# Stack copies with the two batches in turn, and a new instruction order on all engines

### What does this kernel compute?

```python
def attention(x, c):                      # x, c: (64, 128, 256)
    q, k = rope(heads(Wq @ x + bq)), rope(heads(Wk @ c + bk))
    v = heads(Wv @ c + bv)                # 8 heads of 16 channels
    p = softmax(q @ k.T / sqrt(16), axis=-1)
    return Wo @ merge(p @ v) + bo

x = x + tanh(g_xattn) * attention(layernorm(x), ctx)
h = square(relu(layernorm(x) @ W_fc.T))   # 256 -> 1024
y = h @ W_proj.T                          # 1024 -> 256
mem, count = 0, 0
for _ in range(5):
    mem = 0.9 * mem + y - (mem > 1)
    count += (mem > 1)
x = x + tanh(g_ffn) * count / 5
```

### What does the change do?

```diff
@@ SCHEDULE
-    "q": [45], "k": [50], "v": [51], "max": [55, 62, 72, 83, 89, 91, 100, 101], "turn_max": [103],
-    "score": [58, 61, 67, 80, 82, 85, 90, 98], "v_product": [69, 83, 108, 108], "wo": [105],
-    "turn": [64], "fc": [80, 89, 96, 100], "proj": [102, 103, 108, 108, 114, 123, 124, 126],
-    "q_out": [22], "k_out": [22], "v_out": [29], "ctx_high": [60], "xn_high": [59],
-    "exp": [29, 29, 39, 42, 45, 50, 53, 79], "u_out": [53, 87], "attn": [80], "xh": [35],
-    "relu": [50, 53, 61, 74], "square": [50, 61, 73, 83], "high": [52, 71, 80, 84], "y_out": [40],
-    "ctx_low": [52], "rs1": [34], "scaled": [21], "rope": [33], "gated": [52], "x2": [62],
-    "rs2": [19], "low": [46, 58, 58, 68], "stats1": [40], "norm1": [48], "xn_low": [61],
-    "turned": [2, 12], "take_max": [8, 14, 36, 41, 42, 46, 50, 52], "max_parts": [55],
-    "recip": [24], "stats2": [0], "norm2": [11], "xl": [24], "count": [43, 49, 54, 56, 59, 61],
-    "load_x": [12], "load_ctx": [23], "load_residual": [20], "stack": [43, 45], "stack_max": [47],
-    "move_sums": [3], "move_v": [28], "put_sums": [36], "spread_sums": [39], "store": [56],
-    "high_qk": [45], "low_qk": [34],
+    "q": [40], "k": [40], "v": [45], "max": [48, 57, 64, 69, 74, 83, 94, 96], "turn_max": [99],
+    "score": [46, 56, 62, 66, 70, 72, 78, 80], "v_product": [68, 72, 107, 108], "wo": [101],
+    "turn": [62], "fc": [71, 79, 84, 94], "proj": [96, 96, 100, 102, 102, 109, 113, 122],
+    "q_out": [5], "k_out": [8], "v_out": [8], "ctx_high": [61], "xn_high": [40],
+    "exp": [10, 12, 15, 18, 23, 24, 27, 61], "u_out": [57, 71], "attn": [63], "xh": [18],
+    "relu": [27, 33, 44, 56], "square": [32, 38, 54, 67], "high": [35, 40, 57, 67], "y_out": [15],
+    "ctx_low": [68], "rs1": [27], "scaled": [13], "rope": [14], "gated": [61], "x2": [68],
+    "rs2": [11], "low": [32, 37, 65, 70], "stats1": [32], "norm1": [51], "xn_low": [59],
+    "turned": [9, 10], "take_max": [10, 12, 12, 32, 40, 46, 52, 54], "max_parts": [58],
+    "recip": [19], "stats2": [6], "norm2": [7], "xl": [16], "count": [28, 35, 37, 42, 42, 57],
+    "load_x": [17], "load_ctx": [17], "load_residual": [60], "stack": [22], "stack_max": [30],
+    "move_sums": [6], "move_v": [8], "put_sums": [21], "spread_sums": [21], "store": [53],
+    "high_qk": [23], "low_qk": [27],
@@ sync engine
-            def stack_parts(u, b):
+            def stack_parts(u):
                 wait(sp, lo_qk_done, u.count(1, 1))
                 wait(sp, score_mm, u.count(PAIRS, -PAIRS))
-                cols = slice(b * T, (b + 1) * T)
                 for n, (qp, kp) in enumerate(zip(Q_PARTS, K_PARTS)):
-                    first = HALF * b + n
-                    sp.dma_start(stack[u.par][first:HALF * b + KROWS:3, :, :, :].bitcast(F32),
-                                 parts[:, qp:kp + 3:2 + kp - qp, cols].bitcast(F32)
-                                 ).then_inc(stacked[u.par], 16)
+                    for b in range(NB):
+                        first = HALF * b + n
+                        sp.dma_start(stack[u.par][first:HALF * b + KROWS:3, :, :, :].bitcast(F32),
+                                     parts[:, qp:kp + 3:2 + kp - qp, b * T:(b + 1) * T].bitcast(F32)
+                                     ).then_inc(stacked[u.par], 16)
...
-                    for b in range(NB):
-                        if u := due(at, s, 2, "stack", b):
-                            stack_parts(u, b)
+                    if u := due(at, s, 2, "stack"):
+                        stack_parts(u)
```

### What did one profiled run look like?

One profiled execution on the slowest core, in us unless ns is written; L12 is line 12 of the kernel. 1 busy time (PEld: TensorE's weight loads), 2 busy tenths in 40 slices (PEclk: granted clock), 3 DMA queues, 4 the chain that ended last, 5 costly groups with the idle time before them and its releaser, 6 DMA issues.

```text
span 1067.0 us, 21329 instructions
## 1 busy us (share of the span) xinstructions
PE 921.7 (86%) x7874; PEld 716.7 (67%) x7874; DVE 738.7 (69%) x1132; ACT 676.6 (63%) x995; POOL 626.2 (59%) x457
## 2 busy tenths in 40 slices
PE   1376799999999999989999999999989999898996
PEld 1243477777667777766777777767777777666776
DVE  5566557876777777677777777677777777765633
ACT  2143467776666676666767767576667677665763
POOL 4333366665667665566676657576666566663343
PEclk9656689999999999899999999899999999988999
DMA  5626665655666665466666655466666556566120
GB/s 159 96 52 109 107 102 86 106 102 102 108 121 113 96 104 99 94 105 121 112 117 98 105 102 110 90 120 117 117 103 99 100 101 112 105 102 93 43 52 20
DMA packets 123478, 106.72 MB, mean 100 GB/s; under 512 B 22000, under 2 KB 123120, under 8 KB 123376
## 3 DMA queue, kind: packets, MB, share of 16 engines
q1 hardware_dynamic: 123376, 105.37, 55.7%
HBM read 36.11 MB, written 8.91 MB: 42 GB/s over the span
## 4 chain that ended last, share of the span: by engine, by line
PE 56%; DMA 23%; DVE 7%; SPq 7%; issue 4%; ACT 2%; POOL 1%; POOLq 0%; DVEq 0%; ACTq 0%
DMA stack<-mparts 18%; PE score_banks L785 11%; PE y_bank L840 11%; PE gb L826 9%; PE ga L826 9%; PE max_banks L771 7%; PE u_bank L802 6%; SPq L334 5%; DMA stack<-parts 4%; DVE cnt L596 2%; PE ga L748 1%; DVE mx L630 1%; ACT probs L511 1%; SPq L278 1%; DVE mparts L616 1%
## 5 line engine op out<-in xcount | busy, mean ns | idle before, releaser
L630 DVE TENSOR_REDUCE mx<-max_banks 128x4 f32<-128x1024 f32 x256 | 313.7, 1225 | 195.1 <-PE max_banks L771 194.8
L511 ACT ACTIVATE probs<-score_banks 128x1024 f32<-128x1024 f32 x256 | 261.6, 1022 | 157.4 <-PE score_banks L785 152.9
L373 POOL TENSOR_TENSOR hid_lo<-hidden,hid_hi 128x512 fp32r<-128x512 f32 x128 | 187.3, 1472 | 62.5 <-ACT hid_hi L444 52.6
L771 PE MATMUL max_banks<-stack 48*128 48x256 f32 x1024 | 125.7, 326 | 69.8 <-DMA stack<-parts 57.3
L840 PE MATMUL y_bank<-wproj_hi,hid_hi 128*128 128x256 f32 x512 | 169.4, 331 | 0.7 <-POOL hid_lo L373 0.7
L840 PE MATMUL y_bank<-wproj_hi,hid_lo 128*128 128x256 f32 x512 | 154.6, 302 | 0.0
L840 PE MATMUL y_bank<-wproj_lo,hid_hi 128*128 128x256 f32 x512 | 154.2, 301 | 0.0
L785 PE MATMUL score_banks<-stack 50*128 50x256 f32 x1024 | 138.4, 352 | 16.5 <-ACT probs L511 9.6
L771 PEld LDWEIGHTS max_banks<-stack 48*128 48x128 f32 x1024 | 85.6, 204 | 99.8 <-DMA stack<-parts 63.2
L246 POOL TENSOR_TENSOR parts<-qk,parts 128x1024 fp32r<-128x1024 f32 x31 | 73.7, 2377 | 121.5 <-ACT parts L475 121.5
L802 PE MATMUL u_bank<-probs,vp 128*32 128x256 f32 x2048 | 137.6, 400 | 0.0
(11 more groups left out here) (87 smaller groups left out, 1903.3 us busy)
## 6 DMA issues: line engine op xcount, KB each, us to landing
stack<-parts SPq DMA_DIRECT2D x192, 256.0 KB, 7.5
xa<-in_x SPq DMA_DIRECT2D x32, 256.0 KB, 3.0
ca<-in_ctx SPq DMA_DIRECT2D x32, 256.0 KB, 4.0
xr<-in_x SPq DMA_DIRECT2D x32, 256.0 KB, 3.6
oc<-usb SPq DMA_DIRECT2D x128, 64.0 KB, 2.6
rec<-scratch SPq DMA_DIRECT2D x128, 64.0 KB, 2.2
out<-fo SPq DMA_DIRECT2D x32, 256.0 KB, 6.4
stack<-mparts SPq DMA_DIRECT2D x128, 8.0 KB
```

Of the source, the lines that this page charges most:

```text
L373: nc.gpsimd.tensor_tensor(hid_lo[:, f, :, :], hid[f % 2], hid_hi[:, f, :, :].bitcast(F32), ALU.subtract).then_inc(lo_done, 1)
L511: nc.scalar.activation(probs[:, 2 * (h % 4):2 * (h % 4) + 2, :, :], score_banks[:, :, :].rearrange("p b (n t) -> p b n t", n=2), ACT.Exp, ...
L630: nc.vector.tensor_reduce(mx[u.par][:, :, :, h], max_banks[:, :, :].rearrange("p b (n t) -> p n b t", n=2), AX.X, ALU.max, negate=True).th ...
L771: last = nc.tensor.matmul(max_banks[:, b, half * T:(half + 1) * T], q[rows, half * 128:half * 128 + 128], k[rows, :], start=True, stop=True)
```

### What were the times without the change?

| | |
|---|---|
| median of 3 runs | 1071.64 us (1068.33 to 1072.5) |
| profiled execution | 1068.8 us, span 1067.0 us |
| TensorE busy (matmul) | 921.7 us, 86% |
| VectorE, ScalarE, GpSimd busy | 69%, 63%, 59% |
| DMA | 106.72 MB, mean 100 GB/s |
| largest shares of the chain that ended last | TensorE 56%, DMA 23% (of it stack<-mparts 18%) |

### What did the forecast say?

TensorE was taken to bound the kernel, 86% busy. Savings of 1.57 + 0.22 + 0.34 = 2.1 us a unit over about 28 units gave 60 us at best, taken as 40: 1031 us, range 1008 to 1068.

### Faster or slower?

The edit cost 0.64% of the run time.

The changed kernel takes 1076.84 us (median of 18 runs, 1073.97 to 1078.77) against 1068.87 us of the kernel before, taken again in 18 runs. The ratio is 1.0064, with a 95% interval of 1.0049 to 1.0080: 0.6% slower, where 1031 us was forecast. The profiled execution has a span of 1073.4 us.

The account below looks back on a forecast made before the run.

Parts of the forecast that it names:

- Copies late, more lead removes the wait: Stack copies before max product 0: issued late behind score 7; some 3 us more lead removes 1.57 us a unit.
- the term for other waits: Across the steady units: 60 us at best is cut to 40, as some returns in exponentials or rope chain.
- The alternating copies move the same bytes: nothing: The six stack copies by DMA: alternating them moves the same bytes in the same six transfers, so nothing is counted.
- The strongest rival: ScalarE's high_qk waits for GpSimd's rope sum, 2.6 us a unit late; score products stall, about 1085 us; slower: 0.14.

### Why was the prediction wrong?

The forecast was 1031 us, range 1008 to 1068; 1076.84 us was measured, against 1068.87.

**The main cause.** The change puts one gap of TensorE in each unit in the place of another of the same size. In the kernel before, max product 0 waited 1.57 us a unit for the stack copies. In the changed kernel max product 1 waits 2.15 us a unit for VectorE's row maximum, because VectorE's first turn (half of the rotary step) and GpSimd's large product (q and k times the cosines) begin at the same moment and one must stand until the other is done: the turn takes 3.41 us instead of 1.21. They begin together because ScalarE now lets k out behind the copy of the attention sums, and VectorE does its second normalization ahead of the turn. With k's exit moved ahead of that copy and the turn ahead of the normalization, the wait fell from 49.4 to 21.3 us between 200 and 900 us, the clock was full, and the kernel took 1001.79 us instead of 1076.84. Either move alone was not enough: 1094.27 us with k's exit alone, where the product met the normalization (2.71 us instead of 0.73), and 1050.55 us with VectorE's order alone, where the product stood instead (3.43 us) and, still running, held up the normalization (1.45 us instead of 0.73), so that a gap of 1.56 us stood before max product 2. The new order of TensorE takes a part too: max product 1 is due 1.78 us after max product 0 and not 3.12 us, which leaves less room for a late row maximum; no run separates this. The Trainium skill, "SBUF — State Buffer", section "Who interferes with whom", says that VectorE and GpSimd share a pair of ports which the first to issue holds for its whole instruction. The trace agrees, in both directions.

**What makes it slower than before, not merely equal.** The forecast left the fill out. The step of GpSimd that makes the low half of the context moved past the end of the first iteration, behind the one-time set-up of GpSimd, and the first max product started at 38.43 us instead of 35.64. The first reciprocal of the sums, which marks the end of the fill, came at 103.6 us instead of 96.9, and from the first to the last it is 933.0 us against 933.3. With that step of unit 0 put back alone the ratio to the kernel before fell from 1.0064 to 1.0028, so this is 3.9 us of the 8, and the first reciprocal came at 100.2 us. The rest is not separated; in the first 200 us TensorE's waits for row maxima grew from 12.4 to 25.6 us, while those for the stack fell from 13.2 to 4.4.

**"Copies late, more lead removes the wait": right.** With the last score product ahead of more of the work, the stack wait is zero, and the waits for xn_lo and nearly all of those for the maxima's rows are gone too. With the new order and the copies still batch by batch, max product 0 did not wait for the stack either. What was wrong is the step from there to the time, the term for other waits: 2.1 us a unit was taken to reach the end, less a third for other waits. In fact the waits of TensorE between 200 and 900 us were 57.2 us before and 50.8 us after, so nearly nine tenths came back and not a third.

**"The alternating copies move the same bytes: nothing": wrong.** With this part alone in the old order the kernel took 1010.59 us against 1071.98; in the new order, where the other gap hides it, it is worth 0.8% (ratio 1.0064 against 1.0146 with the copies batch by batch). From the first copy's issue to the max product it feeds it was 13.7 us in one unit before (511.46 to 525.15) and 12.9 us in one with the batches in turn (506.54 to 519.42); over the units between 200 and 900 us the medians are 13.8 and 13.0 us. The median time from a copy's issue to its landing fell from 7.5 to 6.5 us. The stack wait halved, from 36.2 to 18.0 us. The Trainium skill, "SBUF — State Buffer", sections "Door 1: The DMA port swizzle" and "Can I just issue two DMAs to hit both halves?", puts partitions 0 to 63 and 64 to 127 on different DMA ports, and finds only 6% from two concurrent transfers on the two halves; batch 0 is written to rows from 0 and batch 1 to rows from 64, and 12.9 against 13.7 us is 6% too, which may be chance. That the ports are the reason was not tested here.

**The clock was left out of the sum, and is more than half of what the copies alone gave.** Between 200 and 900 us the mean granted clock of TensorE was 0.95 before and after the change. It was 1.00 in the two kernels that took 1001.79 and 1010.59 us: the changed kernel with both moves, and the kernel before with only the copies in turn. From the first reciprocal of the sums to the last are 31 units: 30.1 us each before, and 28.2 us with the copies alone changed (94.0 to 969.3 us). A twentieth of 30.1 us, 1.5 us, is an estimate of what the lower clock costs a unit. TensorE's waits went from 57.2 us in 23 units to 41.2 us in 24.8 with the copies alone changed, from 2.49 to 1.66 us a unit, only 0.8 less. The two make 2.3 us, and the unit got shorter by 1.9. So 0.8 us less of waits a unit went with more than twice itself in time. The changed kernel has a gap of 2.15 us a unit again, and a clock of 0.95 again.

**The strongest rival named the wrong instruction.** The prediction's way to a slower kernel put the stall in ScalarE's high half of q and k, ahead of exponentials 4 to 7, with the score products waiting. Between 200 and 900 us TensorE shows no wait for an exponential. But something in the rotary chain of q and k did come late, by 2.2 us a unit, and eat the gain: its first turn, some steps earlier.

### What carries over to other kernels?

When one wait on the bottleneck is taken away, list what comes second at that place, and compare the start times of VectorE and GpSimd instructions that the new order lets begin together; an instruction whose mean time grows from 1247 to 2182 ns with unchanged shapes is the sign. A change made of several parts is judged part by part: here one was worth 61 us by itself and the other gave it all back. And with TensorE near its limit, look at the clock behind a periodic gap too: here it was worth by estimate at least as much as the waits that were saved.

### What did the runs show of the hardware that was not expected?

- VectorE and GpSimd hold each other up whichever comes first: the 32x1024 turn took 3.41 us behind a 2.38 us product that began 0.05 us earlier, and where the turn began 0.04 us earlier the product took 3.43 us. Two normalizations of 128x256 took 2.71 us instead of 0.73, and GpSimd's root on 128x2 took 1.69 us instead of 0.70 beside a turn. VectorE's row maximum, read from PSUM, took 1.21 to 1.23 us in all of them.
- TensorE's clock fell to 0.50 for a few microseconds in most units where it stood still for about 1.4 to 2.2 us (18 times in 23 units of the kernel before, and of the changed kernel), and never between 200 and 900 us in the kernel of 1001.79 us, where the longest gap was 0.9 us, and once (at 719 us) in the kernel with the copies alone changed, where the longest was 1.3 us. It does not follow every gap: around 525 us of the kernel before, a gap of 1.44 us and one of 0.22 left it at 1.00.
- The order of six equal copies, with nothing else changed, moved their median landing from 7.5 to 6.5 us.
